# Last block's product copies regrouped and split between two engines; second top layer placed behind the products of a block

### What does this kernel compute?

```python
# B = 2048 samples, 26 sparse fields, vocabulary 12500, embedding 128, 13 dense inputs
h = relu(dense_x @ bw1 + bb1)
x_bottom = relu(h @ bw2 + bb2)                          # [B, 128]
sparse_embs = emb_tables[field_idx, sparse_x]           # [B, 26, 128], gathered rows
combined = concatenate([x_bottom[:, None, :], sparse_embs], axis=1)
interactions = einsum('bfd,bgd->bfg', combined, combined)
x_final = concatenate([x_bottom, interactions[:, rows, cols]], axis=-1)   # upper triangle, 351
t = relu(x_final @ tw1 + tb1)                           # 128
t = relu(t @ tw2 + tb2)                                 # 64
return sigmoid(t @ tw3 + tb3)
```

### What does the change do?

In the last block the groups form sets of 8, 4 and 4 in place of four sets of 4. The set of 8 takes all of `p_wide[0]`, the other two take the banks of `p_wide[1]`. VectorE makes the first 8, 12 and 8 copies of a set, ScalarE the rest (8, 4 and 8), and ScalarE also takes 4 of the 16 copies of the second set of the block before. In each pair but the first, `layer2` of the pair before comes behind `products(2 * i, 0, 1)`, `relu2` behind VectorE's copies of that set, and `layer3` and `probability` come later too.

```diff
-    p_last = [(0, 4), (4, 8), (8, 12), (12, 16)]
+    p_last = [(0, 8), (8, 12), (12, 16)]
+    V_PIECES = (8, 12, 8)
...
# ScalarE
+            def shared_kept():
+                act.wait_ge(s_prod, NP * B_LAST)
+                for to, at in pieces(1, 0, 1, [QUADS - 1]):
+                    last = nc.scalar.copy(to, at)
+                last.then_inc(s_dots_a, 1)
             def last_kept(m):
                 act.wait_ge(s_prod, NP * B_LAST + m + 1)
-                for to, at in last_pieces(m, range(2 if m == 3 else 3, QUADS)):
+                for to, at in list(last_pieces(m))[V_PIECES[m]:]:
...
                     vectors(2 * i + 1, 1, 1)
-                    if not first:
-                        probability(i - 1)
                     fetch(half, at[10:19])
                     vectors(2 * i + 1, 1, 2)
                     fetch(half, at[19:28])
+                    if not first:
+                        probability(i - 1)
                 vectors(2 * i + 1, 1, 3)
...
                 vectors(2 * i + 1, 1, 0, t_last)
+                shared_kept()
                 vectors(2 * i + 1, 1, 1, t_last)
+                vectors(2 * i + 1, 1, 2, t_last)
                 probability(i - 1)
                 last_kept(0)
-                vectors(2 * i + 1, 1, 2, t_last)
                 vectors(2 * i + 1, 1, 3, t_last)
-                last_kept(1)
                 vectors(2 * i + 1, 1, 4, t_last)
                 vectors(2 * i + 1, 1, 5, t_last)
+                last_kept(1)
                 vectors(2 * i + 1, 1, 6, t_last)
                 last_kept(2)
-                last_kept(3)
...
# VectorE
-                for to, at in last_pieces(m, range(2 if m == 3 else 3)):
+                for to, at in list(last_pieces(m))[:V_PIECES[m]]:
...
                     relu1(i - 1)
+                products_kept(pd, 2 * i, 0, 1, range(QUADS - 1) if last else range(QUADS))
+                if not first:
                     relu2(i - 1)
-                products_kept(pd, 2 * i, 0, 1)
...
# TensorE, last_products
-                pe.wait_ge(s_dots_v, NP * (B_LAST - 1) + m // 2 + 1)
+                if m == 0:
+                    pe.wait_ge(s_dots_v, NP * (B_LAST - 1) + 1)
+                else:
+                    pe.wait_ge(s_dots_v, NP * B_LAST)
+                    pe.wait_ge(s_dots_a, 1)
...
# TensorE, pair
+                products(2 * i, 0, 1, first)
                 if not first:
                     layer2(i - 1, second)
-                products(2 * i, 0, 1, first)
-                if not first:
-                    layer3(i - 1)
                 if last:
                     last_transposes(1)
-                    last_products(0, 0, 0, 4, end=True)
+                    last_products(0, 0, 0, 4)
                     last_transposes(2)
-                    last_products(1, 1, 4, 7)
-                    last_products(2, 1, 7, 8, end=True)
+                    last_products(1, 0, 4, 7)
+                    layer3(i - 1)
+                    last_products(2, 0, 7, 8, end=True)
+                    last_products(2, 1, 8, 9)
+                    last_transposes(3)
+                    last_transposes(4)
+                    last_products(3, 1, 9, 12, end=True)
                     layer1_dense(i, False)
-                    last_transposes(3)
-                    last_products(2, 2, 8, 9)
-                    last_transposes(4)
-                    last_products(3, 2, 9, 12, end=True)
                     last_transposes(5)
-                    last_products(4, 3, 15, 16)
+                    last_products(4, 2, 15, 16)
                     last_transposes(6)
-                    last_products(5, 3, 12, 13)
-                    last_products(6, 3, 13, 15, end=True)
+                    last_products(5, 2, 12, 13)
+                    last_products(6, 2, 13, 15, end=True)
                 else:
                     hidden_layer(i + 1)
                     transposes(2 * i + 1, 1, 1, i, False)
                     transposes(2 * i + 1, 1, 2, i, False)
+                    if not first:
+                        layer3(i - 1)
                     products(2 * i + 1, 1, 0, False)
```

More of the change, by code:

```diff
@@ L193, in pieces, with last_pieces @@
                     yield (to.rearrange("p g (b q) -> p b q g", b=2), view[QUAD * j:QUAD * j + FIELDS, :, :, j, lo:hi])
-        def last_bank(m):
-            return p_wide[m // 2][:, BANK * (m % 2):BANK * (m % 2 + 1)]
-        def last_pieces(m, samples):
+        def last_pieces(m):
+            if m == 0:
+                yield from pieces(1, 1, 0, range(QUADS))
+                return
             g0, g1 = p_last[m]
             s0, s1 = BLOCK + QUADS * g0, BLOCK + QUADS * (g1 - 1) + 1
-            view = last_bank(m)[:, 0:(g1 - g0) * QUADS * FIELDS].rearrange("p (q j g) -> p q j g", j=QUADS, g=FIELDS)
-            for j in samples:
+            view = p_wide[1][:, BANK * (m - 1):BANK * (m - 1) + (g1 - g0) * QUADS * FIELDS]
+            view = view.rearrange("p (q j g) -> p q j g", j=QUADS, g=FIELDS)
+            for j in range(QUADS):
                 for q, (lo, hi) in enumerate(runs):
@@ L456, in relu2, with products_kept @@
                                         ALU.add, ALU.max).then_inc(s_top2, 1)
-            def products_kept(pd, b, par, m):
+            def products_kept(pd, b, par, m, samples=range(QUADS)):
                 dve.wait_ge(s_prod, NP * b + m + 1)
-                for to, at in pieces(pd, par, m, range(QUADS)):
+                for to, at in pieces(pd, par, m, samples):
                     last = nc.vector.tensor_copy(to, at)
@@ L586, in last_products @@
                 pe.wait_ge(s_vecs, NT * B_LAST + c + 1)
-                pe.wait_ge(s_dots_v, NP * (B_LAST - 1) + m // 2 + 1)
+                if m == 0:
+                    pe.wait_ge(s_dots_v, NP * (B_LAST - 1) + 1)
+                else:
+                    pe.wait_ge(s_dots_v, NP * B_LAST)
+                    pe.wait_ge(s_dots_a, 1)
                 for g in range(g0, g1):
                     four = vecs[:, 1, QUADS * g:QUADS * (g + 1), :]
-                    cols = (g - p_last[m][0]) * QUADS * FIELDS
-                    last = nc.tensor.matmul(last_bank(m)[:, cols:cols + QUADS * FIELDS],
+                    bank = g // per_bank if m == 0 else m - 1
+                    cols = BANK * bank + g % per_bank * QUADS * FIELDS
+                    last = nc.tensor.matmul(p_wide[min(m, 1)][:, cols:cols + QUADS * FIELDS],
                                             four.rearrange("p j f -> p (j f)"), four[:, :, 1:VECS],
@@ L606, in layer1 @@
                     pe.wait_ge(s_dots_v, NP * B_LAST + len(p_last))
-                    pe.wait_ge(s_dots_a, len(p_last))
+                    pe.wait_ge(s_dots_a, 1 + len(p_last))
                 else:
```

### What does the profiler show before the change?

The page is one execution under the profiler, slowest core; times in us unless marked ns, Lnnn a source line. Parts: engine busy times, 40 slices in busy tenths (PEclk is TensorE's granted clock), DMA queues, the critical chain, the costliest instruction groups (busy, mean ns, idle before and its releaser), DMA issues.

```text
span 520.8 us, 10723 instructions
## 1 busy us (share of the span) xinstructions
PE 357.6 (69%) x1888; PEld 304.5 (58%) x1888; DVE 285.5 (55%) x1142; ACT 86.9 (17%) x368; POOL 378.4 (73%) x406
## 2 busy tenths in 40 slices
PE   3676767667766775766676866775867667767873
PEld 1465657556655664655555754764756556655762
DVE  5156454746556375455656546375555556556474
ACT  1111121211111121121211102121121211111141
POOL 6777777777777777777777777777777777777750
PEclk9996856968677697878868579697767878776697
DMA  4222222221222212222222222222222222222210
GB/s 113 57 53 58 54 57 56 55 60 53 58 53 57 56 53 59 52 59 54 55 55 53 59 53 57 54 55 58 53 58 53 57 55 54 58 53 59 54 44 0
DMA packets 19860, 28.85 MB, mean 55 GB/s; under 512 B 10959, under 2 KB 13264, under 8 KB 19793
## 3 DMA queue, kind: packets, MB, share of 16 engines
q0 software_dynamic: 12800, 26.24, 19.5%
q1 hardware_dynamic: 4246, 1.67, 1.4%
q10 hardware_dynamic: 2760, 0.46, 0.5%
HBM read 28.31 MB, written 0.01 MB: 54 GB/s over the span
## 4 chain that ended last, share of the span: by engine, by line
POOL 53%; issue 21%; PE 14%; DMA 8%; DVE 4%; ACT 0%; POOLq 0%
POOL gathered L274 53%; PE p_wide L557 8%; DMA gathered<-in_emb,rows 8%; PE top_bank L611 4%; PE t_bank L542 2%; DVE dots L469 2%; DVE dots L462 2%; PE top_bank L619 0%; DVE dots L490 0%; DVE top L449 0%; DVE vecs L488 0%; PE top_bank L624 0%; ACT prob L307 0%; DVE top L455 0%; DVE clipped L412 0%
## 5 line engine op out<-in xcount | busy, mean ns | idle before, releaser
L274 POOL DMA_INDIRECT gathered<-in_emb,rows x400 | 377.7, 944 | 123.9 <-issue 118.2
L462 DVE COPY dots<-p_wide 26x56 f32<-26x56 f32 x992 | 242.5, 245 | 208.6 <-PE p_wide L557 195.9
L557 PE MATMUL p_wide<-vecs 128*128 128x104 f32 x992 | 190.5, 371 | 0.3 <-DVE vecs L443 0.3
L542 PE MATMUL t_bank<-ident,gathered 128*128 128x128 f32 x389 | 105.7, 345 | 119.8 <-DMA gathered<-in_emb,rows 119.3
L557 PEld LDWEIGHTS p_wide<-vecs 128*128 128x128 f32 x992 | 179.7, 280 | 5.6 <-issue 3.7
L542 PEld LDWEIGHTS t_bank<-ident,gathered 128*128 128x128 f32 x389 | 58.9, 166 | 157.2 <-DMA gathered<-in_emb,rows 150.4
L294 ACT COPY vecs<-t_bank 128x494 f32<-128x494 f32 (+5 forms) x329 | 77.8, 300 | 413.1 <-PE t_bank L542 349.9
L611 PE MATMUL top_bank<-dots,tw_pair 128*128 128x128 f32 x224 | 39.6, 348 | 5.8 <-DVE dots L469 5.8
L611 PEld LDWEIGHTS top_bank<-dots,tw_pair 128*128 128x128 f32 x224 | 39.0, 269 | 6.0 <-DVE dots L469 6.0
L619 PE MATMUL top_bank<-top,square_sb 128*64 128x128 f32 x32 | 6.7, 291 | 29.4 <-DVE top L449 29.4
L619 PEld LDWEIGHTS top_bank<-top,square_sb 128*64 128x64 f32 x32 | 3.2, 139 | 32.8 <-issue 30.2
(11 more groups left out here) (32 smaller groups left out, 47.2 us busy)
## 6 DMA issues: line engine op xcount, KB each, us to landing
direct<-in_emb SPq DMA_DIRECT2D x1172, 0.5 KB
direct<-in_emb ACTq DMA_DIRECT2D x876, 0.5 KB
gathered<-in_emb,rows POOLq DMA_INDIRECT x400, 3.1
tw_pair<-in_pair_weights SPq DMA_DIRECT2D x1, 448.0 KB, 4.8
square_sb<-in_square SPq DMA_DIRECT2D x1, 227.5 KB, 3.2
index_sb<-in_index SPq DMA_DIRECT2D x1, 195.0 KB, 3.2
direct_at<-direct_byte SPq DMA_DIRECT2D x9, 0.5 KB, 3.8
first_sb<-in_first SPq DMA_DIRECT2D x1, 117.0 KB
```

The lines of the kernel that those rows point to most:

```text
L274: nc.gpsimd.indirect_dma_start(gathered[:, par, k, :], None, table, bass.IndirectOffsetOnAxis(rows[:, b * GATHERS + k:b * GATHERS + k + 1] ...
L462: last = nc.vector.tensor_copy(to, at)
L542: last = nc.tensor.transpose(t_bank[c % 2][:, (k - k0) * P:(k - k0 + 1) * P], at, ident[:])
L557: last = nc.tensor.matmul(p_wide[m][:, cols:cols + QUADS * FIELDS], four.rearrange("p j f -> p (j f)"), four[:, :, 1:VECS], start=True, st ...
```

### What were the times without the change?

| what | value |
|---|---|
| time, median of three runs | 523.29 us (522.65 to 523.33) |
| profiled execution: its own time, its span | 522.62 us, 520.8 us |
| GpSimd busy | 378.4 us (73%) |
| TensorE matmul busy | 357.6 us (69%) |
| VectorE busy | 285.5 us (55%) |
| ScalarE busy | 86.9 us (17%) |
| chain that ended last, whole span | GpSimd 53%, issue 21%, TensorE 14%, DMA 8%, VectorE 4% |
| GpSimd idle before its gathers | 123.9 us, of which 118.2 us "issue" |
| mean granted clock of TensorE | 0.777 |

### What was expected?

GpSimd's gathers were taken to pace the pairs and the order of copies to bind the last 30 us. Layer 1 3.0 us earlier plus 1.2 us from the clock made 4.2 us: 519.1 us, range 517.8 to 521.2.

### What happened to the run time?

New time over old: 0.9974, so close to no change.

| | before | after |
|---|---|---|
| time, median of 12 runs each | 523.12 us (522.65 to 523.44) | 521.77 us (521.13 to 523.24) |
| ratio after / before | | 0.9974, 95% interval 0.9966 to 0.9982 |
| profiled execution: its own time, its span | 522.62 us, 520.8 us | 523.24 us, 521.2 us |
| mean granted clock of the profiled execution | 0.777 | 0.726 |
| start of the last gather | 502.16 us | 502.84 us |

The kernel became faster by 0.26%, 1.35 us. The profiled execution of before is as quick as the quickest of its twelve and that of after is the slowest of its twelve, so the two traces differ by +0.6 us where the medians differ by -1.35 us. Each trace is therefore read from the start of its last gather, which differs by 0.7 us between them: from there to the end of the span it is 18.64 us before and 18.36 us after.

The account below looks back on a forecast made before the run.

Parts of the forecast that it names:

- 3.0 us from an earlier layer 1: Last stretch: last products out near 508.9, then 1.7 us of copies, so layer 1 starts at 510.6, 3.0 us earlier.
- The pairs are paced by GpSimd, and the moved layers change nothing there.: Pairs: GpSimd's gathers set the pace, idle 118.2 of 123.9 us from its issue gap; moved layers and sigmoid change nothing.
- VectorE's backlog binds before, and goes.: Last 30 us: 5.8 us before layer 1 is VectorE's backlog; copies fall from 13.4 to 9.3 us, starting about 1.2 us earlier.
- Layer 3's wait and ScalarE's wide copies cost 1.2 us together, the last products come at 508.9.: Last stretch: layer 3's wait for VectorE's 12 copies and ScalarE's 8 wide copies, about 1.2 us together; last products near 508.9.
- Layer 1 starts 1.7 us behind the last products.: End: 8 narrow copies on each engine at 0.21 us, 1.7 us, stand behind the last products; layer 1 starts at 510.6.
- The clock stays up for layer 1, worth 1.2 us.: Last layer 1: with a wait under 2 us the clock may stay up, saving 1.7 us; 1.2 us taken for it.
- The strongest way to the other side: Last block: ScalarE's sigmoid wait and wide copies hold TensorE's last tiles by 4 us, the clock falls anyway; 523.6 us.

Follow-up runs that it names:

- the second trace of after: The kernel after, no edit, run again for a second trace: 521.88 us; the profiled execution took 522.55 us.

### Why was the prediction wrong?

The prediction said 519.1 us, 4.2 us faster: 3.0 us from an earlier layer 1 and 1.2 us from a higher clock in it. The measured gain is 1.35 us, in the direction foreseen and a third of the size.

**Main cause of the measured outcome.** The gain is VectorE's backlog of copies removed from the end: before, 5.85 us passed between the last products and layer 1, after 1.9 us. It is small because the last products come 4.1 us later (511.83 us against 507.75; 3.4 us later counted from the last gather). TensorE waits 1.0 us at layer 3 for VectorE's 12 copies; only then is the first set of 8 groups complete, and ScalarE makes 8 wide copies of it (2.15 us) before it copies the transposes that TensorE needs next. With ScalarE's vector copies put ahead of the wide ones the kernel took 519.74 us against 521.88, 2.1 us less. With layer 3 moved out of the way of the first set, it gained 3.44 us over before, against 1.80 us. With spare matmuls in TensorE's three waits from the second one on, which keep the clock at 1.00, it took 520.05 us, 1.8 us less: the products behind the second wait went 1.4 us and layer 1 1.6 us quicker, of which the spare matmuls took a part by ending late. ScalarE couldn't take the ready tiles first: in the Trainium skill, "TensorE: Matmul & The Clock Gate", section "Architectural detail: the array is 16× 32×32, not 1× 128×128", ScalarE's queue is called strictly in order. The trace agrees: the tiles were transposed by 504.41 us, and their copies came at 506.08, right behind the eighth wide copy.

Step by step:

- *The pairs are paced by GpSimd, and the moved layers change nothing there.* Right for the gathers: the last one starts at 502.16 us before, at 502.00 in the second trace of after and at 501.99 with the loop's order put back. But the granted clock in the loop falls from 0.77 to 0.73, which was not foreseen. Nor is the last gather what the end hangs on. ScalarE's copies of the last transposes of the last block but one are: they start behind its fetches of single rows, at 497.08 and 496.36 us in the two traces of after, and the last block's first wide copies stand 6.8 us behind them in both. With the loop's order put back the kernel took 521.36 us against 521.88; whether these 0.5 us are real is open, as the intervals overlap.
- *VectorE's backlog binds before, and goes.* Right. In the trace of after VectorE waits for products ahead of each set of copies of the last block. That the wide copies of the block before it could start about 1.2 us earlier was right too: they start 2.45 us behind ScalarE's copies in place of 3.84. VectorE's copies, put at 9.3 us, took 9.5.
- *Layer 3's wait and ScalarE's wide copies cost 1.2 us together, the last products come at 508.9.* This is the step that failed: the right mechanism, mis-sized. They came at 511.83 and, in a second trace, at 511.11. The two waits are in series, 1.0 and 2.2 us, so 3.2 us in place of 1.2; the 8 wide copies on ScalarE alone take 0.27 us each. And the clock falls in the second wait: from its end to the last products it was 5.2 us at half clock, and at full clock 3.9 us with layer 3 moved and 3.8 us with spare matmuls in the waits.
- *Layer 1 starts 1.7 us behind the last products.* Right: 1.9 us, with 8 copies on each engine in 1.70 us. With the vector copies ahead, layer 1 started at 510.28 us, near the forecast 510.6.
- *The clock stays up for layer 1, worth 1.2 us.* Wrong. Layer 1 took 3.31 to 3.33 us in all five traces without spare matmuls, also where the clock was 1.00 up to its first pass. That a full clock would halve it was right: with spare matmuls in the three waits layer 1 took 1.73 us. The term rested on the length of the last wait alone, 5.85 us before and under 2 us after. In both traces of after the clock had fallen earlier, in the second wait; with the vector copies ahead it fell right behind a last wait of 1.88 us.
- *The strongest way to the other side*, ScalarE holding up the tiles by 4 us with the clock fallen, is what happened, in nearly that size. Yet the kernel was still faster, as even so layer 1 starts a little earlier, counted from the last gather: 10.9 us behind it against 11.4 us.

What stays open: the traces show a gain of only 0.24 to 0.28 us behind the last gather, or 0.38 to 0.46 us behind ScalarE's copies of the last block but one, and the medians 1.35 us. Where those copies start differs from one execution to another: 495.94 to 497.08 us in six traces of kernels that are the same up to there, and 496.30 us in the one trace of before. How far the change moves them is not shown. The profiled executions lie at opposite ends of their spread. Over the twelve runs of after, the four quickest had a mean clock of 0.740 and the four slowest 0.726, so the clock may have a part in the spread; the quick ones were not traced. The Trainium skill, same page, section "What's actually happening", says that the clock gate isn't in step with the kernel, so the same kernel has different counts of slow matmuls from run to run. The runs agree as far as they go: the mean granted clock of the twelve ran from 0.722 to 0.744. That the clock makes the spread of 2.1 us is not shown: with TensorE kept busy in the waits the four runs lie within 0.34 us, but with layer 3 moved, and a slow layer 1, four lie within 0.54 us.

### What carries over to other kernels?

When copies are moved from a loaded engine to an idle one, look at what the idle engine feeds: an engine 17% busy can still be the link that the next tiles pass through, and work put ahead of that link can cost its whole length (here 8 copies, 2.15 us together, put behind that link's own work gave 2.1 us, the clock's part in it). Its busy share also leaves out the transfers it issues: 12 row fetches took 3.8 us of ScalarE's time. Sum such waits in series, from the order of instructions, before calling them small; and place moved work behind the copies that release the next stage. A term for TensorE's clock can't be taken from the length of the last wait alone: here it fell in waits of 2.2 and 1.9 us, and once amid unbroken matmuls. Give it little weight in a point forecast. And when traces of single executions are compared, look for the mark from which the last stretch keeps its length: here that was ScalarE's copies and not the last gather.

### What did the runs show of the hardware?

- The clock can fall in the midst of unbroken matmuls: 0.66 over 508 to 510 us and 0.50 over the next 2 us, both fully busy, behind a stretch from 504.4 to 508.0 us in which TensorE was busy for 1.88 us. It then rose to 0.99 for 512 to 514 us. With TensorE busy for 11.83 of 12 us, through the same stretch of the program, it stayed at 1.00.
- Where two small layers stand in a pair (2 of its TensorE products) changed the mean clock from 20 to 420 us from 0.77 (two traces) to 0.71 to 0.73 (six traces) with the same matmuls and no change in the gathers' pace.
- Copies of 26x28 elements took 0.20 us and of 26x56 elements 0.25 to 0.27 us, on VectorE and on ScalarE: halving the count by doubling the width saves about a third of the time.
- Twelve fetches of one row each, issued by ScalarE, took 3.8 to 4.0 us of its queue, about 0.32 us for each, and none of it counts as busy.
